# A DLRM tower on one core: four samples per interaction product, and the row scaling on GpSimd

**Trace summary.** The page is one execution under the profiler, slowest core; times in us unless marked ns, Lnnn a source line. Parts: engine busy times, 40 slices in busy tenths (PEclk is TensorE's granted clock), DMA queues, the critical chain, the costliest instruction groups (busy, mean ns, idle before and its releaser), DMA issues.

```text
span 781.0 us, 18142 instructions
## 1 busy us (share of the span) xinstructions
PE 578.4 (74%) x6783; PEld 451.0 (58%) x6783; DVE 498.7 (64%) x837; ACT 330.6 (42%) x791; POOL 462.3 (59%) x628
## 2 busy tenths in 40 slices
PE   4576767777877787877777777777768777787866
PEld 3444645656655565656565565665656565655554
DVE  3757566667766767667765767676656667777720
ACT  1335434344444444444533444443344445444522
POOL 5666666666666666666666666666666666661000
PEclk9667759999999999999988999998999899999989
DMA  8200110202011020202020110202011020201010
GB/s 305 102 21 21 38 48 22 68 20 67 20 52 38 20 66 21 67 21 67 22 68 21 40 46 21 67 21 66 21 50 38 21 67 21 67 20 54 1 48 0
DMA packets 27202, 36.43 MB, mean 47 GB/s; under 512 B 8917, under 2 KB 17775, under 8 KB 26607
## 3 DMA queue, kind: packets, MB, share of 16 engines
q1 hardware_dynamic: 13808, 21.65, 8.0%
q0 software_dynamic: 13312, 13.66, 7.8%
HBM read 26.09 MB, written 9.18 MB: 45 GB/s over the span
## 4 chain that ended last, share of the span: by engine, by line
PE 44%; issue 26%; DVE 20%; ACT 7%; DMA 1%; SPq 1%; another core or an unknown queue 0%; DVEq 0%; ACTq 0%
PE bank_a L634 10%; PE bank_z L623 8%; PE bank_z L657 7%; DVE y L425 5%; PE bank_d L690 4%; PE bank_z L701 4%; DVE scaled L407 3%; PE bank_b L643 3%; DVE scaled L382 3%; PE bank_z L670 3%; ACT rows_t L801 3%; PE bank_b L644 2%; DVE y_r L442 2%; DVE mixed L417 2%; ACT h L869 2%
## 5 line engine op out<-in xcount | busy, mean ns | idle before, releaser
L549 POOL DMA_INDIRECT rows<-in_table,ids x416 | 409.6, 985 | 236.8 <-issue 196.2
L417 DVE TENSOR_TENSOR mixed<-bank_a,mixed 64x512 fp32r<-64x512 f32 x128 | 88.2, 689 | 90.9 <-ACT mixed L818 67.4
L818 ACT CAST mixed<-bank_a 64x512 fp32r<-64x512 f32 x128 | 74.3, 581 | 132.0 <-PE bank_a L634 109.0
L634 PE MATMUL bank_a<-wsi_b,scaled 128*128 128x192 f32 (+3 forms) x512 | 90.7, 322 | 45.9 <-DVE scaled L407 43.4
L634 PEld LDWEIGHTS bank_a<-wsi_b,scaled 128*128 128x128 f32 x512 | 79.3, 197 | 76.3 <-DVE scaled L407 69.9
L623 PE MATMUL bank_z<-gram,rows_t 128*128 128x128 f32 x416 | 70.8, 315 | 66.7 <-ACT rows_t L801 59.8
L435 DVE TENSOR_REDUCE y_var<-y_sq 128x32 f32<-128x1024 f32 x64 | 78.1, 1220 | 46.3 <-ACT y_sq L787 44.2
L623 PEld LDWEIGHTS bank_z<-gram,rows_t 128*128 128x128 f32 x416 | 58.7, 215 | 80.5 <-ACT rows_t L801 72.1
L657 PE MATMUL bank_z<-r_vec 128*32 128x35 f32 x4096 | 76.6, 203 | 38.2 <-issue 37.4
L787 ACT ACTIVATE y_sq<-y 128x512 f32<-128x512 f32 x128 | 79.0, 631 | 44.7 <-DVE y L425 40.8
L657 PEld LDWEIGHTS bank_z<-r_vec 128*32 128x32 f32 x4096 | 57.6, 111 | 57.8 <-issue 52.4
(11 more groups left out here) (106 smaller groups left out, 744.4 us busy)
## 6 DMA issues: line engine op xcount, KB each, us to landing
zx<-zs SPq DMA_DIRECT2D x16, 560.0 KB
rows<-in_table,ids POOLq DMA_INDIRECT x416
dense_t<-in_dense_t SPq DMA_DIRECT2D x1, 2048.0 KB
wl<-in_wl SPq DMA_DIRECT2D x1, 1280.0 KB
w<-in_w SPq DMA_DIRECT2D x1, 1280.0 KB
zd<-zx SPq DMA_DIRECT2D x16, 80.0 KB
wsi_b<-in_wsi_b SPq DMA_DIRECT2D x1, 1248.0 KB
zd<-zx SPq DMA_DIRECT2D x16, 70.0 KB
```

Source lines behind the costliest of these rows:

```text
L417: v.tensor_tensor(mixed[other, k % 2, blk, :], bank_m[own, :], mixed[own, k % 2, blk, :].bitcast(F32), ALU.subtract).then_inc(mix_lo, 1)
L549: nc.gpsimd.indirect_dma_start(rows[par][:, c, D * blk:D * (blk + 1)], None, io["table"], bass.IndirectOffsetOnAxis(ap=ids[par][:, n:n + 1 ...
L634: mm = pe.matmul(bank_m[:, o:o + num * PROJ], scaled[:, c, :], wsi_b[:, w0:w0 + num, :], start=(n == 0), stop=(n == len(wins) - 1), skip_g ...
L818: nc.scalar.copy(mixed[own, k % 2, blk, :], bank_m[own, :]).then_inc(mix_hi, 1)
```

**Timings so far.**

| what | value |
|---|---|
| median of three runs | 785.42 us (776.73 to 799.16) |
| profiled execution, own time | 782.84 us |
| profiled span | 781.0 us |
| mean granted TensorE clock | 0.924 of full speed |
| PE busy (matmul) | 578.4 us, 74% |
| PE weight load busy | 451.0 us, 58% |
| DVE busy | 498.7 us, 64% |
| POOL busy | 462.3 us, 59% |
| ACT busy | 330.6 us, 42% |

**Task.**

```python
x = layer_norm(dense_t @ Wd.T, gd, bd)                          # 2048 x 128
y = layer_norm(jnp.einsum('bnd,ed->bne', sparse_t, Ws), gs, bs) # per row: 64 -> 128
y = jnp.einsum('bne,pn->bep', y, Wsi)                           # 26 rows -> 32
y = layer_norm(y, gsi, bsi)
T = jnp.concatenate([x[:, None, :], swapaxes(y, 1, 2)], axis=1) # 33 vectors of 128
Z = jnp.einsum('bnd,bmd->bnm', T, T)                            # the interaction
out = layer_norm(Z[lower triangle] @ Wl.T, gl, bl) * (arange(512) < 384)
h = concatenate([out, dense])                                   # then 512, 256, 1
```

**Modification.** The interaction puts the four samples of a quad into one product: 128 weight columns (32 vectors of four samples) against 140 columns, into a 128x140 result of which only the blocks of equal sample are used. Before, a quarter takes 32 products of 32 weight columns against 35, 2048 in the kernel, and the trace shows each as two records; after, there are eight a quarter, 512 in all. Each quarter's eight products go in batches of 3, 3 and 2, each copied out on its own. The layouts of `mixed`, `y` and `r_vec` change so that the sample is the innermost index. The transfer to DRAM becomes four transfers, one for each sample of a quad. The steps of one quarter are divided over four stages (mix 2, y 3, interaction 4 stages after the transpose). The scaling of rows by `row_r` moves from VectorE (one operation of a quarter) to GpSimd (one 128x64 operation of each half chunk, 14 gathers behind the gather). The row offsets are added to all ids at once at the start. The first layer's dense part is computed in a stage of its own.

```diff
-STAGES = QUARTERS + 2 * BANKS
+STAGES = QUARTERS + 4 * BANKS
+LAG_M, LAG_Y, LAG_R = 2, 3, 4
+LINEAR, DENSE = 10, 11
+SCALE_LAG = CHUNKS + 1
+ZBATCH = [3, 3, 2]
+ZCOLS = QUAD * ITEMS
...
-            def scale_rows(k):
-                ...
-                v.tensor_tensor(scaled[:, a:b, :]..., rows[t % 2][:, a:b, :]..., row_r[:, 2 * a:2 * b]..., ALU.mult)
...
-                for n in range(2 * CHUNKS):
-                    c, blk = divmod(n, 2)
-                    if blk == 0:
-                        nc.gpsimd.tensor_tensor(ids[par][:, n:n + 2], ids_all[...], row_base[:, n:n + 2], ALU.add)
-                        pool.wait_ge(ids_ready, t * CHUNKS + c + 1)
-                        pool.sem_inc(ids_seen, 1)
-                    nc.gpsimd.indirect_dma_start(rows[par][:, c, D * blk:D * (blk + 1)], None, io["table"], ...)
+            def scale_half(m):
+                t, n = divmod(m, 2 * CHUNKS)
+                c, blk = divmod(n, 2)
+                q = group_of(c)
+                if n == 2 * GROUPS[q][0]:
+                    pool.wait_ge(rstd_done, BANKS * t + q + 1)
+                    if t:
+                        pool.wait_ge(mix_done, min(BANKS * (t - 1) + q + 2, BANKS * t))
+                half = slice(D * blk, D * (blk + 1))
+                nc.gpsimd.tensor_tensor(scaled[:, c, half], rows[t % 2][:, c, half],
+                                        row_r[:, n:n + 1].broadcast_to([P, D]), ALU.mult).then_inc(rows_scaled, 1)
...
+            for m in range(ROWS_PER_LANE + SCALE_LAG):
+                if m >= SCALE_LAG:
+                    scale_half(m - SCALE_LAG)
+                if m < ROWS_PER_LANE:
+                    ...
+                    if t >= 2:
+                        if n == 2 * GROUPS[q][0]:
+                            pool.wait_ge(gathered[t % 2][q], (t // 2) * (32 * len(GROUPS[q])))
+                        pool.wait_ge(rows_scaled, m - 2 * (2 * CHUNKS) + 1)
+                    nc.gpsimd.indirect_dma_start(
+                        rows[t % 2][:, c, D * blk:D * (blk + 1)], None, io["table"],
+                        bass.IndirectOffsetOnAxis(ap=ids_all[:, m:m + 1], axis=0)).then_inc(gathered[t % 2][q], 16)
...
-                for n in range(ZQUADS):
-                    for s in range(QUAD):
-                        own = r_vec[:, ZQUADS * q + n, s, :]
-                        mm = pe.matmul(bank_i[PROJ * s:PROJ * (s + 1), n * ITEMS:(n + 1) * ITEMS],
-                                       own[:, Y0:PAD], own, start=True, stop=True)
+                first = sum(ZBATCH[:batch])
+                for n in range(ZBATCH[batch]):
+                    blk, g = divmod(first + n, SPB // QUAD)
+                    items = r_vec[:, 2 * q + blk, :, :].rearrange("e i s -> e (i s)")
+                    mm = pe.matmul(bank_i[:, n * ZCOLS:(n + 1) * ZCOLS], items[:, Y0 * SPB + g:PAD * SPB:QUAD],
+                                   items[:, g::QUAD], start=True, stop=True)
...
-                sp.dma_start(zx.rearrange("j p k g i -> (j p) k g i"), zs[:]).then_inc(z_out, 16)
+                for j in range(QUAD):
+                    sp.dma_start(zx[j], zs[j:P:QUAD, j, :, :, :]).then_inc(z_out, 16)
...
             for w in range(STAGES):                 # TensorE
-                turn, turn_z, second_layer, third_layer, gram_product, first_layer, linear,
-                mix(w), interact(w - 1), project(w)
+                turn(w), mix(w - 2), gram_product(w), interact(w - 4, 0), turn_z, first_layer, second_layer,
+                third_layer, linear, interact(w - 4, 1), project(w - 2), interact(w - 4, 2), first_dense
```

More of the change, by code:

```diff
@@ L58 @@
 QUARTERS = BANKS * TILES
-STAGES = QUARTERS + 2 * BANKS
-ZQUADS = SPB * 2 // QUAD
+STAGES = QUARTERS + 4 * BANKS
+LAG_M, LAG_Y, LAG_R = 2, 3, 4
+LINEAR, DENSE = 10, 11
+ROWS_PER_LANE = TILES * 2 * CHUNKS
+SCALE_LAG = CHUNKS + 1
+ZBATCH = [3, 3, 2]
+ZCOLS = QUAD * ITEMS
 Z_MOVES = len(PLACES) * 16
-Z_OUT = 1 * 16
+Z_OUT = QUAD * 16
 COLS = [("gd", 1), ("bd", 1), ("gsi_p", 1), ("bsi_p", 1), ("gsi_q", STEPS), ("bsi_q", STEPS), ("gl", 3), ("bl", 3),
@@ L88, in block_rows, with tile_of, due @@
     return PLACES[k][0], PROJ - PLACES[k][1]
+def tile_of(w, first):
+    return (w - first) // BANKS
+def due(w, first):
+    return (w - first) % BANKS == 0 and 0 <= tile_of(w, first) < TILES
 def group_of(c):
@@ L147, in tower @@
         sum_x = sb("sum_x", [P, B])
-        ids = [sb(f"ids{i}", [P, 2 * CHUNKS], I32) for i in range(2)]
+        quad = sb("quad", [P, 4, 2 * D])
         rows = [sb(f"rows{i}", [P, CHUNKS, 2 * D]) for i in range(2)]
@@ L163, in tower @@
         y_r = sb("y_r", [P, MIX_BANKS, 2 * SPB])
-        r_vec = sb("r_vec", [P, QUADS, QUAD, ITEMS])
-        zs = sb("zs", [P, BLOCKS, QUADS, STEPS])
+        r_vec = sb("r_vec", [P, 2 * BANKS, ITEMS, SPB])
+        zs = sb("zs", [P, QUAD, BLOCKS, QUADS, STEPS])
         zd = sb("zd", [P, TILE, STEPS])
@@ L185, in tower @@
         ids_ready = sem("ids_ready")
-        ids_seen = sem("ids_seen")
         prep = sem("prep")
@@ L243, in tower @@
         block = ctx.enter_context(nc.Block())
[L245 to L260, removed]
         @block.vector
@@ L315, in _ @@
                                  m.rearrange("p (w o) -> p w o", o=1).broadcast_to([P, WIN_COLS, PROJ]), ALU.add))
-            step(v.memset(r_vec[:, :, :, ONE:X], 1.0))
-            step(v.memset(r_vec[:, :, :, PAD:ITEMS], 0.0))
+            step(v.memset(r_vec[:, :, ONE:X, :], 1.0))
+            step(v.memset(r_vec[:, :, PAD:ITEMS, :], 0.0))
             step(v.memset(zd[:], 0.0))
@@ L378, in square_form @@
                 dve.wait_ge(gram_done, k + 1)
-                if t:
-                    dve.wait_ge(mix_done, min(k - 2, BANKS * t))
                 a, b = GROUPS[q][0], GROUPS[q][-1] + 1
-                v.tensor_tensor(scaled[:, a:b, :], bank_g[:, 0:(b - a) * P].rearrange("p (c n) -> p c n", n=P),
+                if k:
+                    dve.wait_ge(var_done, k)
+                v.tensor_tensor(quad[:, 0:b - a, :], bank_g[:, 0:(b - a) * P].rearrange("p (c n) -> p c n", n=P),
                                 rows[t % 2][:, a:b, :], ALU.mult).then_inc(quad_done, 1)
@@ L397, in row_reciprocal @@
                 if t:
-                    dve.wait_ge(rows_scaled, k - 3)
+                    dve.wait_ge(rows_scaled, 2 * CHUNKS * (t - 1) + 2 * (GROUPS[q][-1] + 1))
                 a, b = GROUPS[q][0], GROUPS[q][-1] + 1
                 v.reciprocal(row_r[:, 2 * a:2 * b], row_std[:, 2 * a:2 * b]).then_inc(rstd_done, 1)
-            def scale_rows(k):
[L403 to L410, removed]
             def keep_low(k, blk):
@@ L425, in keep_y @@
                 v.tensor_tensor(
-                    y[:, k % 2, blk, :].rearrange("e (s p) -> e s p", p=PROJ),
-                    bank_y[blk][:].rearrange("e (s p) -> e s p", p=PROJ),
-                    y_bias[:].rearrange("e (o p) -> e o p", o=1).broadcast_to([P, SPB, PROJ]),
+                    y[:, k % 2, blk, :].rearrange("e (p s) -> e p s", p=PROJ),
+                    bank_y[blk][:].rearrange("e (p s) -> e p s", p=PROJ),
+                    y_bias[:].rearrange("e (p o) -> e p o", o=1).broadcast_to([P, PROJ, SPB]),
                     ALU.add).then_inc(y_kept, 1)
@@ L447, in y_scale @@
                 if k >= BANKS:
-                    dve.wait_ge(z_done, k - 3)
-                quad = (2 * q + blk) * (SPB // QUAD)
+                    dve.wait_ge(z_done, len(ZBATCH) * (k - 3))
                 ins = v.tensor_tensor(
[L451 to L454, removed]
+                    r_vec[:, 2 * q + blk, Y0:PAD, :], y[:, k % 2, blk, :].rearrange("e (p s) -> e p s", p=PROJ),
+                    y_r[:, q, blk * SPB:(blk + 1) * SPB].rearrange("e (o s) -> e o s", o=1)
+                    .broadcast_to([P, PROJ, SPB]), ALU.mult)
                 if blk:
@@ L464, in _ @@
             for w in range(STAGES):
[L465 to L469, removed]
+                if LAG_R <= w < QUARTERS + LAG_R:
+                    y_reciprocal(w - LAG_R)
+                    y_scale(w - LAG_R, 0)
+                    y_scale(w - LAG_R, 1)
+                if LAG_Y <= w < QUARTERS + LAG_Y:
+                    keep_y(w - LAG_Y, 0)
+                    keep_y(w - LAG_Y, 1)
+                if w < QUARTERS:
                     square_form(w)
                     row_mean_square(w)
[L472 to L475, removed]
+                if due(w, LINEAR + 2):
+                    linear_reciprocal(tile_of(w, LINEAR + 2))
+                if LAG_M <= w < QUARTERS + LAG_M:
+                    keep_low(w - LAG_M, 0)
+                    keep_low(w - LAG_M, 1)
+                if LAG_Y <= w < QUARTERS + LAG_Y:
+                    y_mean_square(w - LAG_Y)
+                if w < QUARTERS:
                     row_reciprocal(w)
-                    scale_rows(w)
-                if old:
-                    y_scale(w - 1, 1)
                 if w == 1:
@@ L485, in _ @@
                     top_weights()
```

(198 more changed lines are left out.)

14 lines of the change are left out of this document (6 added, 8 removed).

**Estimate beforehand.** The prediction took GpSimd's gathers and scalings to bound the kernel: 39 us of start, 402 slots of 1.71 us (687) and a tail of about 57 us gave 783 us, range 712 to 835.

**After the run.** Change in run time: +2.4%.

The kernel with the change takes 793.9 us (median of 10 runs, 790.51 to 796.33); the kernel before, run beside it, takes 777.14 us (10 runs). The ratio, which leaves out the slow executions of the kernel before, is 1.0242, with a 95% interval of 1.0207 to 1.0276: slower by 2.4%. The profiled execution of after has a span of 791.5 us at a mean granted clock of 0.941, against 781.0 us and 0.924 before. The profiled execution of before took 782.84 us, 5.7 us over its median, so the two spans differ by 10.5 us where the medians differ by 16.8; what the traces account for is the 10.5.

The account below looks back on a forecast made before the run.

Parts of the forecast that it names:

- TensorE has slack: TensorE, VectorE and ScalarE beside the gathers: 2048 interaction products become 512, waits spread over four stages, so slack was expected there.
- The 203 ns that the prediction put on each of the 4096 small records: TensorE's interaction records before: a saving of 203 ns on each of 4096 overlapping records, taken to lie off the path.
- GpSimd sets the pace, with 1.71 us for a gather and a scaling (a slot): GpSimd in the main loop: 0.96 gather, 0.35 multiplication and 0.40 gaps bound the kernel at 1.71 us, against 1.65 before.
- the prediction's lower bound: GpSimd's slot in the main loop: 1.46 us at the least, with 0.20 for the multiplication and a gap of 0.30.
- 39 + 687 = 726: GpSimd's gathers: a start of 39 us, then 402 slots of 1.71 us (687).
- The start: GpSimd in the first tile: after 14 gathers it waits for the first scale, giving a start of 39 us.
- A tail of 57 us: End of the kernel: the 48 us of before, the last group's scaling and one more interaction stage, about 57 us.
- The sum: Whole kernel: 39 us, plus 687 us of slots, plus a tail of about 57 us, 783 us, no change.
- the stated range: Whole kernel's time: 712 to 835 us, with chances of 0.40 faster, 0.25 the same and 0.35 slower.

**Why the prediction was wrong.**

**The outcome's cause.** In the profiled executions the main loop, from the first to the last transpose, shrank from 699.4 to 675.6 us (-23.8); the drain, from the last transpose to the last copy of the interaction, grew from 16.4 to 52.8 us (+36.4); and the two ends together changed by -2.1: +10.5 us of span. Two causes stand behind this. The main loop gained only 24 us because the new products read both operands with a stride of four floats, and TensorE became its wall. That is shown by a run: with both read contiguously and nothing else altered (other elements than the wanted ones, for the time alone) the kernel took 758.18 us, 0.9768 of the kernel before; the main loop fell to 646.3 us and the drain to 41.9. So 10.9 us of the longer drain are the stride's too. The other 25.5 us (41.9 - 16.4) stay without it, and go with the deeper division into stages: with the interaction one stage later still the drain grew by 10.6 us more (63.4). In that run the main loop grew as well, for a reason that stays open, and no run had fewer stages, so this second cause is read from the traces and borne out by that run, and not shown alone.

A layout with the wanted elements contiguous gave no gain as it was written here: 786.87 us, 1.0098 of the kernel before. Its records were as fast (120 ns), but VectorE's write became strided, and GpSimd, at 1.66 us for a gather and a scaling, held the main loop at 679.3 us.

**TensorE has slack.** This step was wrong. The prediction took the interaction's saving (2048 products become 512) as lying off the path and asked no more of it. One record of the new product took up to 270 ns, against 117 ns for a contiguous record with 128 columns, and 1024 of them kept TensorE busy for 306.9 us where 4096 small ones had taken 76.6 us, with 38.2 us of idle time before them. TensorE, busy for 41.33 of 43 us, became the wall of the main loop. That it is the reads and not the size is shown, in one and the same place of the chain: 252 ns with both operands strided, 250 with only the moving columns strided, 213 with only the weights strided, 120 with neither. Nor was there a saving to be had from the merge alone: with both operands contiguous the 1024 records still kept TensorE busy for 169.8 us, and packed at 120 ns they would be 123 us (an estimate), no less than the 76.6 and 38.2 us of before. The 203 ns that the prediction put on each of the 4096 small records were the lengths of records that overlap; their 76.6 us make 19 ns each.

The Trainium skill, SBUF — State Buffer, "Door 1: The DMA port swizzle", says that SBUF has lines of 16 bytes and that each access which crosses to a new line pays. A stride of four floats is one element a line, and 252 against 120 ns agrees. The same note in the Trainium skill calls strides up to four fp32 free, and the same number contradicts that.

**GpSimd sets the pace, with 1.71 us for a gather and a scaling (a slot).** Wrong with the change as it is, in both halves. The scaling was sized well (0.35 forecast, 0.30 measured), but the gap behind it is 0.16 us, not 0.40: an unhindered slot is 1.46 us, the prediction's lower bound. GpSimd did not set the pace either: it waited, 72.4 us in all, for VectorE's row scale. The last gather came at 703 us where 39 + 687 = 726 was forecast. With the operands contiguous GpSimd did set the pace, at 1.59 us a slot.

**The start.** Right: GpSimd stopped after 14 gathers to wait for the first row scale, and went on at 40.1 us (39 forecast).

**A tail of 57 us.** This is the term that carried the miss. From the last gather to the end it was 88 us (791.5 - 703.2). The forecast added the last group's scaling and one interaction stage to the 48 us that had followed the last transpose. But a list of stages in order is emptied one stage at a time: behind the last transpose stood the interactions of five quarters (18.4 us of the chain) and the linear and top layers of earlier tiles (17.6 us), and no stage skips the other's work. An estimate was to be had from the rows of before: the interaction goes from one stage behind the transpose to four, and three more stages at 11 us a quarter (699.4 us for 63 quarters) are 33 us.

**The sum.** 726 + 57 = 783 was near 791.5 by luck: a loop too long by 23 us and a tail too short by 31 nearly cancelled. The time lies in the stated range; that it would be unchanged was wrong.

**What to carry to other kernels.**

Look at the byte step of both operands of a merged matmul, the weights' too, before counting records, and price the merged product itself: here even the contiguous one saved TensorE nothing (169.8 us busy, 123 if packed, against 76.6 of the small ones and 38.2 of gaps). A chain divided over more stages is paid for once per stage behind the last input, at the price of a whole stage with all that the engines' lists hold (10.6 us for one here); whether the division shortened the main loop no run here shows by itself. When one engine's load is cut, price the next floor in the same way: here TensorE's wall with strides (10.7 us a quarter) and GpSimd's (6.5 slots of 1.59 us, 10.3 us) stood within 4% of each other.

**What the hardware showed beside this.**

- Writes to PSUM with a step of 64 bytes show no cost here: the mixing matmuls, whose output became strided, take 308 ns on average with the change and 322 ns before, and 336 against 339 ns for those with 192 columns. The Trainium skill, SBUF — State Buffer, "Door 1: The DMA port swizzle", has it that any non-contiguous access to PSUM slows matmuls significantly; this trace does not agree.
- VectorE's sum over `y_sq` rose from 1220 to 1896 ns for the same 128x1024 elements when its inner step went from 4 to 64 bytes. Its write of r_vec rose from 736 to 1080 ns when the layout that makes the interaction's operands contiguous gave that write a step of 560 bytes.
- A GpSimd operation that meets a VectorE operation with two operands in SBUF can be held up: 0.97 us for a scaling that takes 0.30. With the layout that makes the interaction's operands contiguous, 47 of the 71 scalings that met a write of r_vec took over 0.36 us, and none of the 345 others. The Trainium skill, GPSIMD Engine Reference, "Specifications", names this contention, and the trace agrees.
